# Dividing the load of x evenly over two DMA queues in a graph layer

## The diff under test

The eight blocks of x go four to each queue. SyncE loads the first block of every quarter, ScalarE the second block of every quarter. Before, the last quarter (two blocks) was one load of SyncE's, and ScalarE had three blocks. `centre(3)` now waits for two loads as the other quarters do.

```
             for q in range(NQ):
-                end = q * QB + 1 if q < NQ - 1 else NB
-                sp.dma_start(base[:, q * QB:end, :], x_v[:, q * QB:end, :]).then_inc(x_loaded[q], 16)
+                sp.dma_start(base[:, q * QB:q * QB + 1, :], x_v[:, q * QB:q * QB + 1, :]).then_inc(x_loaded[q], 16)
...
-                dve.wait_ge(x_loaded[q], 32 if q < NQ - 1 else 16)
+                dve.wait_ge(x_loaded[q], 32)
...
-            for q in range(NQ - 1):
+            for q in range(NQ):
                 act.dma_start(base[:, q * QB + 1:(q + 1) * QB, :],
                               x_v[:, q * QB + 1:(q + 1) * QB, :]).then_inc(x_loaded[q], 16)
```

## The program it belongs to

```
h = maximum(layernorm(x), 0)            # x: 8192 x 64, float32
Ax = adj @ h                            # adj: 8192 x 8192, float32 (268 MB)
outer = 0.01 * sum(h * Ax, axis=1)      # one number for each row
out = x + 1.0 - 0.1 * h - outer
```

## Where the time went without the edit

| | before |
|---|---|
| median of 3 runs | 639.24 us (638.93 to 639.65) |
| profiled execution, time | 639.01 us |
| its span | 637.1 us |
| busy TensorE / VectorE / ScalarE / GpSimd | 557.1 / 606.3 / 141.8 / 14.5 us |
| moved by DMA | 272.68 MB, mean 428 GB/s |
| chain that ended last | PE 59%, DMA 28%, issue 6%, DVE 5% |

### Profiler output for the unedited kernel

How to read it: one execution, slowest core, us unless ns; L and a number is a source line. 1 busy time by engine, 2 the same in 40 slices (tenths; PEclk the granted TensorE clock), 3 DMA queues, 4 the chain that set the end, 5 groups by cost and what they waited for, 6 DMA issues and landing times.

```text
span 637.1 us, 7633 instructions
## 1 busy us (share of the span) xinstructions
PE 557.1 (87%) x2112; PEld 379.7 (60%) x2112; DVE 606.3 (95%) x811; ACT 141.8 (22%) x409; POOL 14.5 (2%) x14
## 2 busy tenths in 40 slices
PE   0699999999999989898898889889888999999996
PEld 0476666666666656665565666566565666666664
DVE  7979999999999999898999989899898999999998
ACT  3532122212222122121221211221221221222121
POOL 0044000000000000000000000000000000000000
PEclk9999999999999999899999989999999999999999
DMA  9999999999999999999999999999999999999999
GB/s 379 438 411 428 428 439 428 424 455 416 443 435 424 441 419 440 426 430 444 430 426 432 442 426 442 429 427 444 426 442 426 420 434 434 422 429 428 427 423 362
DMA packets 12565, 272.68 MB, mean 428 GB/s; under 512 B 1552, under 2 KB 1680, under 8 KB 3856
## 3 DMA queue, kind: packets, MB, share of 16 engines
q1 hardware_dynamic: 11840, 271.78, 99.4%
q10 hardware_dynamic: 720, 0.85, 0.4%
HBM read 270.53 MB, written 2.10 MB: 428 GB/s over the span
## 4 chain that ended last, share of the span: by engine, by line
PE 59%; DMA 28%; issue 6%; DVE 5%; DVEq 1%; ACT 1%; SPq 0%; POOLq 0%
PE gram L350 58%; DMA adj_rows<-adj 27%; DVE adj_rows L324 3%; PE gram L365 2%; DVEq L324 1%; DVE total L269 1%; DMA base<-x 1%; DVE h L270 0%; DVE h L292 0%; ACT hT L403 0%; DVE squares L275 0%; DVE hilo L302 0%; DVEq L332 0%; ACT gram L390 0%; DVE hilo L301 0%
## 5 line engine op out<-in xcount | busy, mean ns | idle before, releaser
L324 DVE SCALAR_TENSOR_TENSOR adj_rows<-adj_rows,gram 128x1536 f32<-128x1536 f32 (+1 forms) x384 | 576.6, 1572 | 23.2 <-PE gram L350 15.2
L350 PE MATMUL gram<-hT,weights 128*128 128x512 f32 x2048 | 542.8, 408 | 52.4 <-DVE adj_rows L324 50.3
L350 PEld LDWEIGHTS gram<-hT,weights 128*128 128x128 f32 x2048 | 368.5, 189 | 226.5 <-DVE adj_rows L324 157.2
L407 ACT CAST weights<-hT 128x128 fp32r (+1 forms) x64 | 27.4, 428 | 341.7 <-PE gram L350 341.7
L437 ACT ACTIVATE unread<-partial 128x6 f32 (+1 forms) x63 | 13.1, 208 | 115.9 <-DVE adj_rows L324 115.9
L365 PE MATMUL gram<-ident,hilo 128*128 128x128 f32 x64 | 14.3, 405 | 22.3 <-DVE hilo L302 20.7
L324 DVE DVE_READ_ACCUMULATOR adj_rows<-adj_rows,gram x384 | 31.7, 82 | 0.0
L409 ACT CAST weights<-hT 64x128 fp32r (+1 forms) x64 | 28.8, 450 | 0.8
L408 ACT CAST weights<-hT 64x128 fp32r (+1 forms) x64 | 28.5, 445 | 0.7
L365 PEld LDWEIGHTS gram<-ident,hilo 128*128 128x128 f32 x64 | 11.2, 209 | 25.2 <-issue 21.0
L441 ACT ACTIVATE base<-base,outer (+1 forms) x63 | 22.0, 349 | 7.2
(11 more groups left out here) (20 smaller groups left out, 6.3 us busy)
## 6 DMA issues: line engine op xcount, KB each, us to landing
adj_rows<-adj SPq DMA_DIRECT2D x21, 6144.0 KB, 24.8
adj_rows<-adj SPq DMA_DIRECT2D x19, 4096.0 KB, 25.0
adj_rows<-adj SPq DMA_DIRECT2D x23, 2048.0 KB, 21.6
adj_rows<-adj SPq DMA_DIRECT2D x3, 1280.0 KB, 28.9
adj_rows<-adj SPq DMA_DIRECT2D x2, 1536.0 KB, 25.7
out<-base SPq DMA_DIRECT2D x1, 1792.0 KB, 29.3
base<-x SPq DMA_DIRECT2D x3, 256.0 KB, 3.9
base<-x ACTq DMA_DIRECT2D x3, 256.0 KB, 4.2
```

The source lines that it names most:

```text
L324: return nc.vector.scalar_tensor_tensor(out=a, in0=a, scalar=-R_CONST, in1=products, op0=ALU.mult, op1=ALU.mult, accum_out=accum)
L350: ins = nc.tensor.matmul(out_j, weights[:, k, s, :], hT[:, c + j:c + j + BANK], start=(s == 0), stop=(s == 1))
L407: nc.scalar.copy(weights[:, r % 2, 0, :], rows[:, b, r, :])
```

## Expected

The prediction took SyncE's DMA stream, 271.78 MB at 99.4% occupancy, to bound the kernel. The moved block's 0.6 us summed to 0 and slack covered ScalarE's issue and the landing, giving 639.2 us, range 638.4 to 640.2.

## Timing with the edit

The edit hardly moved the run time (+0.41%).

| | before | after |
|---|---|---|
| median, lowest to highest (22 runs each) | 639.29 us (638.93 to 640.16) | 642.45 us (638.85 to 644.7) |
| ratio to before | | 1.0041, 95% interval 1.0029 to 1.0052 |
| profiled execution, its span | 639.01, 637.1 us | 638.97, 637.0 us |

The kernel became slower by 0.41%, and its median rose by 3.2 us. The spread says more than the median: six of the 22 executions after took 638.85 to 639.11 us, as before, and sixteen took 641.24 to 644.7. The one that the profiler recorded is of the six.

A forecast was written before the change was run, and what follows sets the result against it.

The forecast's parts named there:

- the stream bounds the kernel and no byte is added: SyncE's DMA queue, engines occupied 99.4% of their span: the end goes by bytes moved; moving 256 KB sums to 0.
- ScalarE's extra issue is free: ScalarE's start: a fourth load issue costs about 0.46 us, taken up by more than 2 us of slack before the first Square.
- the price of a turn: Last block of x on ScalarE's queue: 8 packets alternating with adj packets of 0.86 us, 6.9 us more, landing at 15.5.
- the way to slower: Adj packets twice the mean: block lands near 22.4, VectorE stands still about 4 us, end about 643.5 us; chance 0.09.
- lateness is hardly absorbed: From VectorE's wait for the last block to the kernel's end: about 4 us carried through, 639.2 to 643.5 us.

## Looking back

### Why the prediction was wrong

**The main cause.** The last block of x moved from SyncE's queue, where it stood ahead of every adj load, to the end of ScalarE's queue, where its 2 KB packets take turns with adj packets of up to 48 KB. In a traced execution of the changed kernel that took 641.65 us (median before: 639.29) it landed at 21.1 us, VectorE, which wants it at 18.03, idled 2.89 us for it, the first refill of adj left 2.1 us later, and the stream, which bounds the kernel, lost 2.3 us. That the other slow executions went the same way is judged from their times: only this one of them has a trace. Issued after the first Square instead, the block cost a VectorE wait of 6.80 us and 645.14 us in the traced execution; the same late bytes sent to a tile nobody reads cost 639.81 us in the median, that is nothing beyond their own transfer; and with the first adj loads cut from 48 and 32 KB to 16 KB a partition, the changed kernel took 639.57 us, and none of eleven runs was above 640.55.

**Right: the stream bounds the kernel and no byte is added.** Before and after moved 272.68 MB. The traced execution of 641.65 us moved them at 426 GB/s where the kernel before has 428: its loss is time that the stream missed.

**Right: ScalarE's extra issue is free.** The table load slid from 2.22 to 2.70 us, and the first Square began at 6.59 against 6.60.

**Wrong step: the price of a turn.** The prediction saw that the block's 8 packets for each DMA engine may take turns with adj packets, but priced a turn at the mean packet of SyncE's queue, 23 KB and 0.86 us. So it had the eight turns at 6.9 us and the block landed by 15.5 us, ahead of 18.03. That mean is over the whole kernel: the loads of 16 KB a partition and less are in it, x and the output, and the 4-byte packets that end a load (1,552 of the 12,565 packets of the page before are under 512 B). What counts is the first loads: 6,144 KB over 128 partitions is 48 KB, a figure that the page's list of DMA issues gave. Such a packet takes 1.82 us (median of the trace's packet records) and one of x 0.08 us; eight turns of 1.9 us are 15.2 us and not 6.9, and after 8.6 us they come to 24, by this estimate. The bound was 6 us past VectorE's need and not 2.5 us short of it. It also bears on the spread: 6 us on 639.3 is 645.3, and the slowest of the changed kernel's 32 executions took 645.23.

**Right in mechanism, wrong in its chance: the way to slower.** The prediction's one sentence on the other side named packets of twice the mean, a landing near 22.4 us, a wait of about 4 us and an end at 643.5 us; the median is 642.45. It got a chance of 0.09, while 22 of the 32 executions measured in all (16 of 22 and 6 of 10) took 641.2 us and more. The prediction left the size of the packets opposite open, though the first loads of adj are of that size.

**Right, but without a reason: lateness is hardly absorbed.** The same sentence carried a wait of about 4 us whole to the end (639.2 to 643.5). One may think otherwise, since VectorE later waits 23 us in all for TensorE's products and for adj, and could make up for a late start. It can for itself, not for the stream: the four slots are full, and the first refill waits for VectorE's first releases (42.95 us before, 48.89 with the block issued after the first Square). Before, the DMA engines ran at 360 GB/s from 46 to 48 us; with the block issued late it was 4. Against the traced execution before, a wait of 2.89 us came through as 2.6 and one of 6.80 as 6.1.

**What stays open.** How many packets are left when adj starts differs from execution to execution, with all loads issued at the same moments. ScalarE's queue from 8 to 26 us in the trace of 638.97 us (landing at 13.8) and in that of 641.65 (landing at 21.1), then the latter from 14 to 22 us (packets, MB, share):

```profile
q10 hardware_dynamic: 28, 0.03, 0.5%
...
q10 hardware_dynamic: 50, 0.07, 1.0%
...
q10 hardware_dynamic: 16, 0.02, 0.8%
```

### What to carry to other kernels

Before moving a small load that someone waits for to a second queue, ask what stands opposite it: its worst landing is, by the estimate above, the moment when the turns begin plus the number of its packets for each DMA engine times the duration of the other queue's packets at that moment (here 8 times 1.9 us), and those come from the sizes of the loads in flight then, not from a mean over the kernel. Here the block was safe ahead of the bulk in the same queue (landed at 8.6 us); beside the bulk it was safe when the bulk's first packets were cut to 16 KB a partition (639.57 us). When the times spread, read them all before trusting one trace: here the recorded execution was one of the six in 22 that show nothing.

### What the runs showed of the hardware that was not expected

- Two queues with equal numbers of equal loads did not drain together. The even split, 1 MB on each, left x packets of ScalarE's queue behind when adj began, in the execution of 638.97 us too (last landing 13.8 us against 8.6 before).
- A load of 256 KB that met loads with 48 KB a partition from its start took 18.28 us to land. Issued at 2.2 us, most of its rows ahead of adj, it took 11.6 and 18.9 us in two traces beside such loads and 10.4 us in one beside loads with 16 KB; the median of ScalarE's four loads of x is 4.7 us.
- A load ends with its slowest DMA engine: in the execution of 641.65 us only four of the 16 still moved rows of the last block after 14 us, and all of VectorE's wait of 2.89 us fell after that.
- Packets of 2 KB between packets of up to 48 KB cost the stream nothing measurable (639.81 us, with 0.26 MB more to move, against 639.33); only the waiting costs.
